# Second block's turn moved behind the first expert product, context turns in other banks, wide layers' front over six banks

## The edit

In the three routed expert layers the turn of block 1 is issued behind the first expert product (in the first layer also behind the context turns), and ScalarE's copy and VectorE's split of block 1 move behind the context work or the late gates. The context turns go to banks 4, 5, 2 and 3, and the wait for their copies stands behind the turn of block 1 instead of ahead of block 2's. In the attentions with 64-wide heads the front's turns take banks 0 to 3 and the router products banks 4 and 5, and the router product and its copy come one step later.

```diff
--- before.py
+++ after.py
@@ -441,7 +441,7 @@
     k_bank = lambda j: psum[:, j % 4, 0:HALF]
     key_banks = lambda b: slice(4 * (b % 2), 4 * (b % 2) + 2)
     turn_bank = lambda j: psum[:, 6 + j % 2, 0:HALF]
-    ctx_bank = lambda j: psum[:, (6, 7, 4, 5)[j], 0:HALF]
+    ctx_bank = lambda j: psum[:, (4, 5, 2, 3)[j], 0:HALF]
 
     def load_early(sp):
         for dst, src in early:
@@ -1835,8 +1835,6 @@
 
             pe.wait_ge(sems[f"rows_in{s % 2}"], uses(i, s) * ROWS_IN + ROWS_IN)
             pe.wait_ge(sems["block_low"], b + 1)
-            if own and isinstance(b, int) and b == 2:
-                t["ahead"]["turns_taken"](pe)
             for c in range(DC):
                 for h in range(BT):
                     last = nc.tensor.transpose(turn_ps(s % 2)[:, c, h * P:(h + 1) * P],
@@ -1873,7 +1871,6 @@
                     t["sum_codes"](pe)
                 if blocks is HEAD and j == len(order):
                     turn(0, 0, 0)
-                    turn(1, 0, 1)
                 if j:
                     b, u = order[j - 1]
                     pe.wait_ge(sems["hidden_out"], (v0 + j) * OUT + HIDDEN0)
@@ -1896,10 +1893,12 @@
             t["count_chosen"](pe)
             t["sum_codes"](pe)
             turn(0, 0, 0)
-            turn(1, 0, 1)
         first(0, 0, 0, 0)
         if own:
             t["ahead"]["turn"](pe)
+        turn(1, 0, 1)
+        if own:
+            t["ahead"]["turns_taken"](pe)
         run(pe, body)
         shared_blocks(TAIL, U0 + BLOCKS * per_expert, R0 + BLOCKS)
 
@@ -1966,9 +1965,9 @@
         else:
             first_weights()
         take(0, 0)
-        take(1, 1)
         if own:
             t["ahead"]["turned_out"](act)
+        take(1, 1)
         run(act, body)
         if RESULT_ON_ACT:
             take_result(act, BLOCKS - 1, (BLOCKS - 1) // DEPTH, (BLOCKS - 1) % DEPTH)
@@ -2093,7 +2092,6 @@
         if shared:
             low(w2l[0], w2[0], w2h[0], "w2_low")
             low(w1l[1], w1[1], w1h[1], "w1_low")
-        split_block(1, 1)
         if silu:
             shared_result(dve, 3, 6)
         elif shared:
@@ -2102,6 +2100,7 @@
             t["gates_late"]()
         if own:
             t["ahead"]["normalise_apply"](dve)
+        split_block(1, 1)
         run(dve, body)
         if not RESULT_ON_ACT:
             take_result(dve, BLOCKS - 1, (BLOCKS - 1) // DEPTH, (BLOCKS - 1) % DEPTH)
@@ -2429,12 +2428,12 @@
     def logits_at(s):
         if small:
             return output_at(s - 4)
-        return rows_at(s - 1)
+        return rows_at(s - 2)
 
     def logits_out_at(s):
         if small:
             return output_at(s - 5)
-        return rows_at(s - 2)
+        return rows_at(s - 3)
 
 
     uses = []
@@ -2447,9 +2446,9 @@
             uses += [("values", values_at(s) * AV + m) for m in range(AV)]
         if output_at(s) is not None:
             uses.append(("output", output_at(s)))
-        if rows_at(s) is not None:
+        if small and rows_at(s) is not None:
             uses.append(("rows", rows_at(s)))
-        if logits_at(s) is not None:
+        if small and logits_at(s) is not None:
             uses.append(("logits", logits_at(s)))
     place = {use: k for k, use in enumerate(uses)}
     left_by = {"q": sems["q_out"], "square": sems["sq_copied"], "square_turned": sems["sq_out"], "values": sems["att_out"],
@@ -2463,6 +2462,30 @@
         if before >= 0:
             pe.wait_ge(left_by[uses[before][0]], uses[before][1] + 1)
         return spare(kind, k)
+
+    def rows_bank(b):
+        return spare("rows", b) if small else psum[:, b % 4, :]
+
+    def logits_bank(b):
+        return spare("logits", b) if small else psum[:, 4 + b % 2, :]
+
+    def take_rows_bank(pe, b):
+        if small:
+            return take_spare(pe, "rows", b)
+        if b == 0:
+            pe.wait_ge(sems[scores_read], GROUPS)
+        if b >= 4:
+            pe.wait_ge(front["turned_left"], b - 3)
+        return rows_bank(b)
+
+    def take_logits_bank(pe, b):
+        if small:
+            return take_spare(pe, "logits", b)
+        if b == 0:
+            pe.wait_ge(sems["pt_out"], GROUPS)
+        if b >= 2:
+            pe.wait_ge(front["logits_left"], b - 1)
+        return logits_bank(b)
 
     def score_banks(g):
         return psum[:, 2 * (g % 2):2 * (g % 2) + 2, 0:4 * keys].rearrange("p b (h k) -> p b h k", k=keys)
@@ -2606,9 +2629,9 @@
                 if output_at(s) is not None:
                     output(output_at(s))
                 if rows_at(s) is not None:
-                    front["turn"](pe, rows_at(s), take_spare(pe, "rows", rows_at(s)))
+                    front["turn"](pe, rows_at(s), take_rows_bank(pe, rows_at(s)))
                 if logits_at(s) is not None:
-                    front["route"](pe, logits_at(s), take_spare(pe, "logits", logits_at(s)))
+                    front["route"](pe, logits_at(s), take_logits_bank(pe, logits_at(s)))
 
         @block.scalar
         def _(act):
@@ -2696,7 +2719,7 @@
                 if scores_at(s) is not None:
                     exps(scores_at(s))
                 if rows_at(s) is not None:
-                    front["turned_out"](act, rows_at(s), spare("rows", rows_at(s)))
+                    front["turned_out"](act, rows_at(s), rows_bank(rows_at(s)))
 
         def add_row(pool, b):
             where = slice(b * TPB, (b + 1) * TPB)
@@ -2921,7 +2944,7 @@
                 if normed_at(s) is not None:
                     front["normalise"](dve, normed_at(s))
                 if logits_out_at(s) is not None:
-                    front["logits_out"](dve, logits_out_at(s), spare("logits", logits_out_at(s)))
+                    front["logits_out"](dve, logits_out_at(s), logits_bank(logits_out_at(s)))
                 if values_at(s) is not None and small:
                     values_out(values_at(s))
                 if squares_at(s) is not None:

```

## The program it belongs to

```python
x = x + tanh(g_xattn[n]) * attention_n(layernorm(x), ctx)   # 77 context rows a batch, 16 heads
x = x + tanh(g_ffn[n])   * experts_n(layernorm(x))
...
# experts of layers 0, 1 and 3: the two best of 8 experts for each token
_, topk_idx = lax.top_k(logits, 2)
h = act(tokens @ W1[e] + b1[e])
y = y + gate_e * (h @ W2[e] + b2[e])
# layer 0 has 1 shared expert for all tokens, layer 3 has 2, layer 1 has none (and two units of 512 an expert)
# layer 2: one dense unit with a low-rank term chosen by top-1
# attention 0 and 3 have heads of 16, attention 1 and 2 heads of 64;
# attention 1 normalises the context with a layer norm of its own
```

## Where the time went without the edit

| | |
|---|---|
| time, median of 3 runs | 1887.81 us (1886.94 to 1891.42) |
| the profiled execution's own time | 1891.23 us |
| its span in the profile | 1889.4 us |
| mean granted TensorE clock | 0.947 |
| TensorE matmul busy | 1703.7 us (90%) |
| VectorE busy | 1265.5 us (67%) |
| ScalarE busy | 941.6 us (50%) |
| GpSimd busy | 541.5 us (29%) |

### One profiled run, no edit

The page is one execution under the profiler, slowest core; times in us unless marked ns, Lnnn a source line. Parts: engine busy times, 40 slices in busy tenths (PEclk is TensorE's granted clock), DMA queues, the critical chain, the costliest instruction groups (busy, mean ns, idle before and its releaser), DMA issues. The chain is left out here.

```text
span 1889.4 us, 32108 instructions
## 1 busy us (share of the span) xinstructions
PE 1703.7 (90%) x11648; PEld 1411.7 (75%) x11648; DVE 1265.5 (67%) x2324; ACT 941.6 (50%) x1681; POOL 541.5 (29%) x499
## 2 busy tenths in 40 slices
PE   6998799988899997499999979999789889889997
PEld 4666699953677776499999747888579656679996
DVE  6885677748346553788887668667364678866764
ACT  4652366535777671366666325444254245424760
POOL 2231233251224331244444121000200043413426
PEclk9998899999999987699999989999789999989999
DMA  3002588520100000577676420000000010024764
GB/s 116 12 24 62 170 255 252 168 76 20 52 1 12 12 7 21 202 232 229 224 231 220 148 82 20 1 1 1 9 22 1 12 49 18 18 69 150 254 189 134
DMA packets 96389, 178.41 MB, mean 94 GB/s; under 512 B 25968, under 2 KB 60682, under 8 KB 95162
## 3 DMA queue, kind: packets, MB, share of 16 engines
q1 hardware_dynamic: 84072, 144.23, 23.6%
q0 software_dynamic: 11904, 32.52, 6.0%
q10 hardware_dynamic: 288, 0.00, 0.0%
HBM read 149.70 MB, written 27.00 MB: 94 GB/s over the span
## 5 line engine op out<-in xcount | busy, mean ns | idle before, releaser
L1771 POOL DMA_INDIRECT f_block_rows_home<-normed_x,f_token_of_sb x138 | 170.2, 1233 | 284.2 <-PE psum L1842 230.0
L1820 PE MATMUL psum<-f_block_h_sb,f_w1h_home 128*128 128x256 f32 x736 | 213.0, 289 | 10.9 <-issue 6.0
L1820 PE MATMUL psum<-f_block_l_sb,f_w1h_home 128*128 128x256 f32 x736 | 208.8, 284 | 0.0
L1820 PE MATMUL psum<-f_block_h_sb,f_w1l_home 128*128 128x256 f32 x736 | 208.7, 284 | 0.0
L2494 PE MATMUL psum<-a_xT_home,context_w 128*128 128x256 f32 x704 | 179.5, 400 | 17.9 <-PEq L123 14.3
L1830 PE MATMUL psum<-f_w2h_home,f_hidden_h_home 128*128 128x256 f32 x644 | 187.9, 292 | 3.9 <-DVE f_hidden_l_home L2025 2.4
L1830 PE MATMUL psum<-f_w2l_home,f_hidden_h_home 128*128 128x256 f32 x644 | 182.1, 283 | 0.0
L1830 PE MATMUL psum<-f_w2h_home,f_hidden_l_home 128*128 128x256 f32 x644 | 182.1, 283 | 0.0
L2659 ACT ACTIVATE a_probsT_sb<-psum 77x1024 f32<-77x1024 f32 (+1 forms) x128 | 130.7, 1021 | 78.4 <-PE psum L2546 75.8
L2494 PEld LDWEIGHTS psum<-a_xT_home,context_w 128*128 128x128 f32 x704 | 130.7, 195 | 48.6 <-issue 24.1
L1820 PEld LDWEIGHTS psum<-f_block_h_sb,f_w1h_home 128*128 128x128 f32 x736 | 141.4, 192 | 18.6 <-issue 18.5
(11 more groups left out here) (318 smaller groups left out, 3814.3 us busy)
## 6 DMA issues: line engine op xcount, KB each, us to landing
f_w_sb<-in_f_w SPq DMA_DIRECT2D x161, 512.0 KB, 4.8
sorted_y<-f_result_sb SPq DMA_DIRECT2D x46, 256.0 KB, 3.3
normed_x<-f_xn_all SPq DMA_DIRECT2D x24, 256.0 KB, 2.1
f_b_row_sb<-in_f_b SPq DMA_DIRECT2D x46, 128.0 KB, 3.7
f_w_sb<-in_f_w SPq DMA_DIRECT2D x23, 256.0 KB, 5.0
f_w_sb<-slots SPq DMA_DIRECT2D x16, 256.0 KB, 5.8
f_block_rows_home<-normed_x,f_token_of_sb POOLq DMA_INDIRECT x138, 4.1
residual<-in_x SPq DMA_DIRECT2D x8, 256.0 KB, 6.2
```

What stands on the lines that cost most here:

```text
L1771: nc.gpsimd.indirect_dma_start(block_rows[b % 2][:, h, :], None, xs, bass.IndirectOffsetOnAxis(ap=column, axis=0)).then_inc(sems[f"rows_in ...
L1820: last = nc.tensor.matmul(hid_ps(q)[:, m, :], w, rhs, start=(j == 0), stop=(j == len(parts) - 1))
```

## On the chip

The edit saved 1.1% of the run time.

| | before | after |
|---|---|---|
| time, median of 4 runs each | 1889.62 us | 1867.76 us |
| ratio (95% interval) | | 0.9886 (0.9868 to 0.9904) |
| the profiled execution's span | 1889.4 us | 1865.5 us |
| mean granted TensorE clock | 0.947 | 0.956 |
| TensorE matmul busy | 1703.7 us | 1691.1 us |

The kernel is faster by about 21.9 us (1.1%), within the range and beyond the likeliest case of 1872.6. The matmuls are the same, 11648 in both profiles. TensorE is busy 12.6 us less with them, which fits a higher clock: 0.956 of full speed was granted on average, and not 0.947.

What follows compares the result with a forecast made beforehand. The prediction took the kernel as a chain of stages with TensorE 90% busy, so time is won only where TensorE waits at a seam. Five seams sum to -15.2 us, from 1887.8 to 1872.6 us, range 1865 to 1881.

Steps and rivals of the forecast that it cites:

- the likeliest case of 1872.6: Whole kernel: 1887.8 us becomes 1872.6 us, range 1865 to 1881; chance 0.91 of faster by over 0.3%.
- First expert layer: Start of first expert layer: shared and first expert products run before the second turn; second-stage product from 228.51 to about 220, -8 us.
- Second expert layer: Start of second expert layer: 5.53 us idle for second block's rows; first product about 4.9 us sooner at half clock, -3.5 us.
- Last expert layer: Start of last expert layer: no wait to win; later turn, copy and split stand bare before second block's product, +1.8 us.
- Second layer's front: Front of the second layer's attention: TensorE is busy at half clock there, -1 us.
- Third layer's front: Front of the third layer's attention: three 1.25 us waits for VectorE and part of a longer one go, -4.5 us.
- one more step of lag breaks that ring: Third layer's front: router product and its copy one step later end the waits for VectorE, -4.5 us.
- The ring: Third layer's front: logits product waits 1.25 us for its bank's reader, behind a normalise that waits for the turn just before.
- The other side: Expert layers: weight loads and gathers set the pace and give head starts back; last layer's 1.8 us stay, 1889.6 us.
- the sum of 15.2 us: All five seams: -8 - 3.5 + 1.8 - 4.5 - 1 = -15.2 us, so 1887.8 becomes 1872.6 us.

## Looking back

### Why the prediction was right, and where it was not

The change made the kernel 1.1% faster, 1867.8 against 1889.6 us, in two halves of equal weight: the edit to the expert layers alone took 9.0 us off (ratio 0.9952), the edit to the wide layers' front alone 8.9 us (0.9953). In the expert layers TensorE had stood idle for the second block's rows while products were ready; they now run inside that wait. In the front, the stretch from a layer's first turned rows to the first transpose behind its router products, a second bank for those products cut a ring of waits between TensorE and VectorE: that bank alone gave a ratio of 0.9929 and a third-layer front of 26.1 instead of 34.8 us.

The prediction added up five stretches, here called seams; each is judged by the trace, in us from the same instruction to the same instruction.

- First expert layer, predicted -8 us by running the last shared product and the first expert product inside the wait for the second block's rows. The mechanism was right and the size somewhat large: from the turn of block 0 to the first product of block 2 the seam fell from 28.8 to 21.4 us in the two profiles, and by 6.1 us against the mean of five profiles with the old order (27.56). At the second-stage product, where the prediction put its 8 us, it was 5.95 us (24.01 to 18.06 behind the turn of block 0). The shared product was taken at 3.7 us and took 4.77, since part of it still ran at the lower clock (0.73 granted). The prediction gave both products the credit. With the second turn moved only behind the last shared product the seam was 22.8 us, so the shared product is most of the gain, 4.8 of 6.1 us (27.56 - 22.78); the first expert product's place adds 1.3, since residual add, context normalisation and context turns follow in both.
- Second expert layer, predicted -3.5 us: the first product no longer waits behind the second block's turn. Right in kind: from the turn of block 0 to the first product of block 1 it was -3.9 us in the pair (18.6 to 14.7) and -2.8 with the expert edit alone (15.8), but the old order varied from 15.1 to 18.7 over six profiles, and by the means the gain is 2.5 us (17.7 to 15.2).
- Last expert layer, predicted +1.8 us, since no wait hides the later turn, copy and split there. Right in sign, too large: +1.1 us (11.3 to 12.4 in both kernels with the edit). The turn (0.6 us) and 1.46 us of idle do stand bare, but the first expert product, freed from the second turn, starts 0.35 us sooner after the first (2.06 against 2.41 us), and the idle ahead of block 2's product fell from 0.86 to 0.28 us.
- Second layer's front, from its first turn to the count of the chosen, predicted -1 us: -0.7 us (26.5 to 25.8). With the new banks and no added step it was 23.3 us, with the added step alone 27.8: here the added step gives back most of what the banks win. A kernel with the whole change but for that step was not run; in the edit to the fronts alone it made no difference to the time (1875.93 us with it, 1875.83 without).
- Third layer's front, predicted -4.5 us by the step "one more step of lag breaks that ring". This is the step that failed. The ring was read rightly (the product waits for the copy, the copy stands behind a normalise, the normalise waits for the turn just before), but not what closes it. With the lag alone (router product and its copy one step later, nothing else) the front took 34.2 us against 34.8, and the kernel kept its time (ratio 0.9996). The bank closes it: through the two spare banks every router product lay in one and the same, so each waited for the copy of the one before. With two banks for them, one for the rows and no lag, the front took 26.1 us. The prediction never asked which bank each product gets. That the front gained all the same is luck: the edit carried the second router bank beside the lag.
- The size was also short, for a second reason: it counted waits alone. Of the 8.1 us that the third layer's front lost, 3.15 are idle time of TensorE, and 4.95 are its own matmuls running faster, the granted clock in the stretch going from 0.63 to 0.79 (0.79 to 0.80 in all four profiles with the second router bank, 0.63 to 0.71 in the four without).
- The other side, that the head starts would be given back by loads and gathers: not seen. The first layer's products stood 8.5 us earlier at block 2 and were still 9.5 us earlier at the next attention's first query product. At the first turn of the second layer's front it was 7.0 us (727.24 to 720.22), so 2.5 us were lost again in the attention between them, which the edit does not touch ahead of its front.

By the seams of the one pair of profiles the change is worth 19.0 us. With the means for the two expert layers whose old order varied, it is 16.3 (-6.1 - 0.7 - 2.5 - 8.1 + 1.1); the two halves, timed apart, add to 17.9. The measured 21.9 us has an interval from 18.1 to 24.9. Part of it need not be the edit's: in the profile after, the end of the last attention, which the edit does not touch, is 3.8 us shorter at a granted clock of 0.90 against 0.81, and it is 4.2 us shorter with the lag alone too, in a kernel that is no faster than the one before. Why the clock's low stretch falls there in some executions was not tried.

So the sum of 15.2 us came near the measured gain partly by luck: the front was sized too small and by a step that does nothing here, and the first two expert layers, by the means, somewhat too large.

### What to carry to other kernels

When an in-order engine waits for data at a seam, look for ready work that stands behind the wait in program order; the first piece moved into the wait gives most, here 4.8 of 6.1 us, and where there is no wait the same reordering costs. When two kinds of result alternate through two buffers, write down which buffer each use gets: an even pattern gives each kind one buffer, here a second one cut the wait, and a later step for producer and consumer together did not. Count the clock at such a seam as well: here 8.1 us went, of which 3.15 were waits, and the rest were the same matmuls at a higher clock.

### What was not expected of the hardware

- The clock paid more than the waits. In the third layer's front the same matmuls kept TensorE busy for 19.05 us at a granted clock of 0.63 and for 14.10 us at 0.79. In the timeline before, the router product took 1.04 us at the higher level (2.4 GHz) at 1340.05, with no wait ahead of it, and 2.03 us at the lower (1.2 GHz) from 1346 on, behind waits of 3.78 and 1.25 us. The lower level also covers a part of the last shared product in the first expert layer, before and after the change: it took 5.95 us (granted 0.57 from 213.0 to 218.4) and then 4.77 us (0.73 from 204.3 to 208.6), against 3.68 us for 16 matmuls of the same kind at the higher level.
- VectorE's normalise, 0.73 us for two in a quiet stretch, took 7.45 us for eight while GpSimd added rows to the residual:

```profile
1330.17 7.45 DVE L913 TENSOR_SCALAR f_xn<-residual,mv,rstd 128x256 f32<-128x256 f32 x8
```

```profile
1331.11 6.36 POOL L926 TENSOR_TENSOR residual<-residual,context_w 128x512 f32<-128x512 f32 x5
```

  1.86 us a pair, against 0.73. One by one, the last five of the eight start at 1331.15, 1332.46, 1333.73, 1335.00 and 1336.28, each within 0.13 us after the start of an add of 1.27 to 1.31 us, and a single one of them took 1.35 us. They stand ahead of the first copy of a router product, for which TensorE waits (2.17 us; before the change six of them took 4.89 us and the wait was 3.78 us). The Trainium skill, "SBUF — State Buffer", section "SBUF: two separate sides", says that VectorE and GpSimd share one port pair as an exclusive lock: when a VectorE instruction in a 2-port mode, or one with two SBUF inputs against a GpSimd instruction that reads SBUF, meets a GpSimd instruction, the one that starts first keeps the pair for its whole instruction. The trace agrees: the eight take 4.5 us longer (7.45 - 4 x 0.73) than at the quiet rate beside 6.36 us of GpSimd's adds, one normalise for each add. Whether the normalise runs in a 2-port mode, no run here shows, and none took the adds away, so the cause is argued, not shown.
- The second block's rows landed at varying times: in the second expert layer the second turn, which waits for them in the old order, came 6.5 to 6.9 us behind the first in five of the six profiles with that order and 4.0 us in one.
